# DLRM tower: the Gram products of each sample in a 32-column strip of the TensorE array

**Profile.** How to read it: one execution, slowest core, us unless ns; L and a number is a source line. 1 busy time by engine, 2 the same in 40 slices (tenths; PEclk the granted TensorE clock), 3 DMA queues, 4 the chain that set the end, 5 groups by cost and what they waited for, 6 DMA issues and landing times. The chain is left out here.

```text
span 661.9 us, 5889 instructions
## 1 busy us (share of the span) xinstructions
PE 433.5 (65%) x2179; PEld 334.2 (50%) x2179; DVE 257.4 (39%) x451; ACT 207.5 (31%) x345; POOL 289.2 (44%) x300
## 2 busy tenths in 40 slices
PE   6753288438393958919485491975839377676898
PEld 4542177427282646717345461653726354453777
DVE  7752266245251716318261441813716020202311
ACT  4420224232240423405042231432404242424443
POOL 7877710726445071452707246063452727072000
PEclk9987579859586886969779697796969879796989
DMA  8911221212121110212202021031110101020000
GB/s 227 253 49 52 55 57 32 56 28 65 32 60 45 36 51 23 71 44 46 55 20 70 20 57 48 16 72 32 44 45 14 52 20 52 8 54 20 1 1 1
DMA packets 23204, 32.77 MB, mean 50 GB/s; under 512 B 6643, under 2 KB 16502, under 8 KB 23176
## 3 DMA queue, kind: packets, MB, share of 16 engines
q0 software_dynamic: 9344, 19.16, 11.0%
q1 hardware_dynamic: 13832, 13.24, 8.4%
HBM read 32.36 MB, written 0.01 MB: 49 GB/s over the span
## 5 line engine op out<-in xcount | busy, mean ns | idle before, releaser
L357 POOL DMA_INDIRECT gat<-in_tbl,idx x288 | 283.3, 984 | 309.6 <-PE front L390 166.3
L443 PE MATMUL gram<-ct 128*128 128x108 f32 x1024 | 143.0, 298 | 132.0 <-issue 56.6
L443 PEld LDWEIGHTS gram<-ct 128*128 128x128 f32 x1024 | 136.5, 212 | 137.9 <-ACT z L572 71.8
L677 DVE COPY z<-gram 32x216 f32<-32x216 f32 x128 | 49.1, 384 | 323.9 <-remote 182.9
L669 DVE TENSOR_SCALAR ring<-idb,rowid 125x516 fp32r<-125x516 int32 x192 | 133.3, 743 | 51.8 <-remote 22.6
L416 PE MATMUL prod<-ring,tab_hi 125*128 125x512 f32 x240 | 104.4, 435 | 32.6 <-issue 24.4
L572 ACT COPY z<-gram 32x216 f32<-32x216 f32 x128 | 42.2, 330 | 223.1 <-remote 159.4
L418 PE MATMUL prod<-ring,tab_lo 125*128 125x512 f32 x240 | 100.4, 418 | 0.0
L390 PE MATMUL front<-ident,gat 128*128 128x128 f32 x288 | 56.4, 317 | 47.4 <-issue 21.9
L564 ACT COPY ct<-front 128x512 f32<-128x512 f32 (+2 forms) x80 | 74.6, 994 | 9.1 <-issue 3.7
L390 PEld LDWEIGHTS front<-ident,gat 128*128 128x128 f32 x288 | 40.8, 163 | 70.7 <-issue 63.8
(11 more groups left out here) (70 smaller groups left out, 205.5 us busy)
## 6 DMA issues: line engine op xcount, KB each, us to landing
idb<-in_ids_t SPq DMA_DIRECT2D x24, 258.0 KB
gat<-in_tbl,idx POOLq DMA_INDIRECT x288
oh<-in_tbl SPq DMA_DIRECT2D x3, 448.0 KB
oh<-in_dense_t SPq DMA_DIRECT2D x4, 256.0 KB
gat<-in_tbl SPq DMA_DIRECT2D x2, 448.0 KB
h<-in_tbl SPq DMA_DIRECT2D x2, 448.0 KB
w1z<-in_w SPq DMA_DIRECT2D x1, 702.0 KB
w2s<-in_w SPq DMA_DIRECT2D x1, 512.0 KB
```

Of the source, the lines that this page charges most:

```text
L357: nc.gpsimd.indirect_dma_start(out=gat[:, t % GS, i, :], out_offset=None, in_=tables[f][:, :], in_offset=bass.IndirectOffsetOnAxis(ap=idx[ ...
L443: ins = nc.tensor.matmul(gram[:, c % 2, i, 0:SPG * NF].rearrange("p (j f) -> p j f", j=SPG), four.rearrange("p j f -> p (j f)"), four[:, : ...
L677: ins = nc.vector.tensor_copy(z1[QUAD * j:QUAD * (j + 1), c * CG:(c + 1) * CG, :], gram[QUAD * j:QUAD * (j + 1), c % 2, :, NF * j:NF * (j ...
```

**Starting point.**

| what | before |
|---|---|
| median of 3 runs | 662.15 us (658.36 to 670.45) |
| profiled execution: its own time, its span | 663.69 us, 661.9 us |
| granted TensorE clock, mean share of full speed | 0.814 |
| PE busy (matmul) | 433.5 us, 65%, 2179 instructions |
| PEld busy (weight load) | 334.2 us, 50%, 2179 |
| DVE busy | 257.4 us, 39%, 451 |
| ACT busy | 207.5 us, 31%, 345 |
| POOL busy (GpSimd) | 289.2 us, 44%, 300 |
| instruction DMA queues | 18 packets, 0.29 MB and 10 packets, 0.08 MB |

**Task.**

```python
e = jnp.stack([tbl_0[ids[:, 0]], ..., tbl_25[ids[:, 25]]], axis=1)      # 2048 x 26 x 128
combined = jnp.concatenate([e, r_dense_x[:, None, :]], axis=1)          # 2048 x 27 x 128
interact = jnp.einsum('bfd,bgd->bfg', combined, combined)
z = interact[:, _TRIU_I, _TRIU_J]                                       # i < j: 351 per sample
h = jnp.concatenate([z, r_dense_x], axis=1)
h = jnp.maximum(h @ W_top1 + b_top1, 0.0)     # 479 -> 512
h = jnp.maximum(h @ W_top2 + b_top2, 0.0)     # 512 -> 256
y = h @ W_top3                                # 256 -> 1
```

**Patch.** Before, one matmul multiplies the 128 columns of four samples by their 108 used columns, and only the four 27x27 blocks on the diagonal are copied: two copies of 32 partitions by ACT and two by VectorE per chunk. After, there is one matmul per sample, 27 columns by 27, whose result goes to partitions 32j to 32j+26. A chunk's products lie in one PSUM bank of four in turn, before in two banks, of two sets in turn. One copy of all 128 partitions takes a chunk out: ACT the even chunks, VectorE the odd ones.

```diff
-        gram = psum("gram", [P, 2, CG, P])
+        gram = psum("gram", [P, 4, SB])
+        def gram_bank(n):
+            return gram[:, n % 4, 0:CG * NF].rearrange("p (i f) -> p i f", f=NF)
@@ TensorE, gram_chunk
-                if n >= 2:
-                    pe.wait_ge(gram_act, n - 1)
-                    pe.wait_ge(gram_dve, n - 1)
+                if n >= 4:
+                    pe.wait_ge(gram_dve if c % 2 else gram_act, GC // 2 * (t - 1) + c // 2 + 1)
                 for i in range(CG):
-                    four = ct[:, t % 2, c * CG + i, :, :]
-                    ins = nc.tensor.matmul(gram[:, c % 2, i, 0:SPG * NF].rearrange("p (j f) -> p j f", j=SPG),
-                                           four.rearrange("p j f -> p (j f)"), four[:, :, 0:NF], start=True, stop=True)
+                    for j in range(SPG):
+                        one = ct[:, t % 2, c * CG + i, j, 0:NF]
+                        ins = nc.tensor.matmul(gram_bank(n)[QUAD * j:QUAD * j + NF, i, :], one, one, start=True, stop=True)
                 ins.then_inc(gram_done, 1)
@@ ScalarE, copy_gram (now called for even c only)
-                for j in (0, 1):
-                    ins = nc.scalar.copy(z1[QUAD * j:QUAD * (j + 1), c * CG:(c + 1) * CG, :],
-                                         gram[QUAD * j:QUAD * (j + 1), c % 2, :, NF * j:NF * (j + 1)])
-                ins.then_inc(gram_act, 1)
+                nc.scalar.copy(z1[:, c * CG:(c + 1) * CG, :], gram_bank(GC * t + c)).then_inc(gram_act, 1)
@@ VectorE, copy_gram (now called for odd c only)
-                for j in (2, 3):
-                    ins = nc.vector.tensor_copy(z1[QUAD * j:QUAD * (j + 1), c * CG:(c + 1) * CG, :],
-                                                gram[QUAD * j:QUAD * (j + 1), c % 2, :, NF * j:NF * (j + 1)])
-                ins.then_inc(gram_dve, 1)
+                nc.vector.tensor_copy(z1[:, c * CG:(c + 1) * CG, :], gram_bank(GC * t + c)).then_inc(gram_dve, 1)
@@ VectorE, pick_pairs
-                dve.wait_ge(gram_act, GC * (t + 1))
-                dve.wait_ge(gram_dve, GC * (t + 1))
+                dve.wait_ge(gram_act, GC // 2 * (t + 1))
+                dve.wait_ge(gram_dve, GC // 2 * (t + 1))
```

More of the change, by code:

```diff
@@ L200, in build @@
         prod = psum("prod", [P, SB])
-        gram = psum("gram", [P, 2, CG, P])
+        gram = psum("gram", [P, 4, SB])
         back = psum("back", [P, SB])
         tail_banks = [front[:, i, :, :].rearrange("p f s -> p (f s)") for i in range(2)]
-        tail_banks += [gram[:, i, 4 * k:4 * k + 4, :].rearrange("p g s -> p (g s)") for i in range(2) for k in range(2)]
+        tail_banks += [gram[:, i, :] for i in range(4)]
         tail_banks += [front[:, 0, 1:TCH, :].rearrange("p f s -> p (f s)")]
@@ L275, in spread_ids @@
         def spread_ids(m):
-            return gram[:, m % 4 // 2, 4 * (m % 2):4 * (m % 2) + 4, :].rearrange("p g s -> p (g s)")
+            return gram[:, m % 4, :]
+        def gram_bank(n):
+            return gram[:, n % 4, 0:CG * NF].rearrange("p (i f) -> p i f", f=NF)
         def products_home(b, m):
@@ L633, in _ @@
                         place_columns(*q)
-                    elif kind == "G":
+                    elif kind == "G" and q[1] % 2 == 0:
                         copy_gram(*q)
@@ L673, in copy_gram @@
                 dve.wait_ge(gram_done, GC * t + c + 1)
-                if c == 0 and t > 0:
+                if c == 1 and t > 0:
                     dve.wait_ge(z1_turned, t)
-                for j in (2, 3):
-                    ins = nc.vector.tensor_copy(z1[QUAD * j:QUAD * (j + 1), c * CG:(c + 1) * CG, :],
-                                                gram[QUAD * j:QUAD * (j + 1), c % 2, :, NF * j:NF * (j + 1)])
-                ins.then_inc(gram_dve, 1)
+                nc.vector.tensor_copy(z1[:, c * CG:(c + 1) * CG, :], gram_bank(GC * t + c)).then_inc(gram_dve, 1)
             def pick_pairs(t):
-                dve.wait_ge(gram_act, GC * (t + 1))
-                dve.wait_ge(gram_dve, GC * (t + 1))
+                dve.wait_ge(gram_act, GC // 2 * (t + 1))
+                dve.wait_ge(gram_dve, GC // 2 * (t + 1))
                 if t > 0:
@@ L727, in _ @@
                 for c in range(GC):
-                    copy_gram(t, c)
+                    if c % 2:
+                        copy_gram(t, c)
                     if ahead_of(t)[c]:
```

**After the run.** The edit cost 4.9% of the run time.

| what | before | after |
|---|---|---|
| median of 10 runs | 661.2 us (654.91 to 670.45) | 690.96 us (687.13 to 694.13) |
| ratio to before | 1 | 1.0487 (95% interval 1.045 to 1.0524) |
| span of the profiled execution | 661.9 us | 688.3 us |
| granted TensorE clock, mean | 0.814 | 0.742 |
| PE busy, matmul instructions | 433.5 us, 2179 | 387.0 us, 5251 |

The account below looks back on a forecast made before the run. The prediction took TensorE's late instructions during gathers, tile by tile, as the bound. Adding 112 us for 13 tiles with gathers behind them and some 12 us for the others gave 786 us; predicted 785, range 705 to 865.

Parts of the forecast that it names:

- What sets the pace: Gathers of tile t+2 start once TensorE has transposed tile t; TensorE's instructions were read as arriving late while gathers are issued.
- What is left over after a burst: Gram chunks of a tile remaining after the gathers: about 2.8 of 4 with the change, against about 0.7 before.
- The price of a pair: Time of one 27-column weight load and matmul: between a quarter and all of 120 ns, say 55 ns.
- 8.6 us more for each of 13 tiles: Tiles with gathers behind them: left-over Gram pairs take 9.9 us against 1.3, 112 us in all.
- a left-over of 0.7 chunk: Gram work of a tile in the kernel before still waiting after the gathers, counted as 1.3 us.
- 12 us more in the tiles without a burst behind them: Tiles without gathers behind them: about 6 us more each, some 12 us together.
- Copies and banks count for nothing: VectorE's copies fall from 128 to 32, counted as nothing; four banks remove short waits of about 1 us.
- The strongest way to the other side: Overlapping strips give 25 ns pairs; if copies cause the stall, banks save about 3 us a tile: 625 us. Faster: 0.06.
- the forecast of slower: Whole kernel slower by over 2%, given a chance of 0.89.

**Why the prediction was wrong.**

The main cause of the measured outcome: while GpSimd issues a tile's gathers, TensorE starts only some 80 to 100 pairs of weight load and matmul in 25.5 us (a burst: from the tile's first gather to 3.3 us after its last), about as many with 27 columns as with 108, and the change raises the Gram pairs of a tile from 64 to 256. About 160 to 190 of them are left over when the burst ends and delay the transposes that release the next burst, by 2.7 us on the mean of 12 tiles, 32.4 us in all. With the gathers left out, the changed kernel took 376.9 us and the kernel before 432.2: without bursts the change is a gain of 55 us.

- *What sets the pace (the gathers of tile t+2 wait for the transposes of tile t, and TensorE lacks instructions during the burst)*: right in what it does to the time, and no longer only inferred. The number of pairs per burst is nearly the same for wide pairs, narrow pairs, half as many narrow pairs, and a mixture: 67 to 90, 79 to 98, 80 to 111 and 81 to 104. What differs between these is the size and the number of the matmuls that wait. A gain of 55 us without bursts and a drop to 573 us when the gathers wait for the Gram products rule out that the narrow products are dear by themselves. Not right is that the instructions arrive late: in the tile at 363 us, 157 pairs ran at once before any packet of TensorE's instruction queue had come since the burst began, so their instructions were on the chip while TensorE crawled. The Trainium skill, "Runtime: NRT & Kernel Launch", section "Instruction fetch mechanics", says that each engine fetches its instructions in blocks of 16 KiB through a DMA queue while it runs, and that the cost is mostly hidden. The trace agrees on the blocks (41 packets and 0.67 MB on the instruction queue, against 18 and 0.29 MB), and it does not contradict the hidden cost: of the 278.0 us that TensorE stood in front of Gram matmuls, 264.5 lie in bursts; outside them five waits of 1.5 to 2.4 us, 9 us in all, each end 1.4 us behind the landing of such a packet.
- *What is left over after a burst (2.8 of 4 chunks, 179 pairs)*: right, 159 to 193 in the 13 traced tiles with a burst of their own, 178 on the mean.
- *The price of a pair (55 ns, between 29 and 120)*: this is the step that failed. Outside bursts 256 pairs take 2.63 us, 10.3 ns each, below the lower bound of 29. That bound scaled a wide pair by its columns, as if pairs ran one after the other. In one traced tile the left-over 190 pairs took 4.25 us, of which 1.64 were another wait for instructions, not 9.9; in the eight tiles whose left-over pairs ran with no other matmul between, 159 to 191 pairs took 2.3 to 4.5 us, 3.4 on the mean. With 3.4 in place of 9.9 the prediction's own sum gives 701 us instead of 786. The Trainium skill, "TensorEngine Tiling (Array Packing)", section "Tiling Modes", says that tiles of the array can execute weight loads and matmuls in parallel; the 10.3 ns agree with it, but no run here has the same pairs in a single strip.
- *8.6 us more for each of 13 tiles*: it was 2.7 us for each of 12. Nearly all of that is the price. A second miss goes the other way: the kernel before was given a left-over of 0.7 chunk in every tile, but in 7 of these 12 tiles all 64 pairs were done in the burst, with one to eight later matmuls behind them, and the other five left 8 to 16 pairs.
- *12 us more in the tiles without a burst behind them*: wrong in sign. At 2.63 against 7.67 us a tile's Gram products are cheaper without a burst; the stretch behind the last burst became 0.8 us shorter, and the second burst began 5.2 us earlier.
- *Copies and banks count for nothing*: the first half held. VectorE and ACT lost 40.6 and 34.2 us of busy time, and no wait of TensorE ends with a copy of Gram results any more, yet the kernel lost time: as far as the traces show, those waits had only covered the missing instructions. What the banks alone are worth was not tried.
- *The strongest way to the other side (pairs at 25 ns and a stall that comes from the copies)*: its first half was true, more than that; its second half was not, and without it the forecast of slower held.

It stays open what holds back instructions that are already on the chip during a burst: the gathers' traffic, their number of descriptors, or the generation of these by GpSimd. This was not tried.

**What to carry to other kernels.**

Before an instruction is split into several smaller ones, look at which idle times of the engine end with "issue" in the middle of a chunk, and what else moves data then: in this kernel, where TensorE was already short of instructions there, their number counted and not their size. Count the instructions per stretch in both traces; a number that stays the same while the work changes points to a limit on starting them. Before calling it late fetching, look in the DMA records for packets of the instruction queue in that stretch: in the tile shown there were none. What helped here was to place most of the short instructions outside the burst: one wait that held the gathers back brought the changed kernel from 691 to 573 us, and the kernel before from 646 to 583.

**What the runs showed of the hardware.**

Narrow fp32 products in the four column strips in turn run at 10.3 ns per pair of weight load and matmul, against 120 ns for a 128x108 pair that gives four samples at once: per sample 21 ns against 60, since each sample takes two pairs and a wide group takes two as well. Mixing wide pairs with tiny ones of 27 columns by 1 costs some 0.13 us at each change: a group of two wide and six tiny pairs repeats every 0.56 us, where the pairs alone would need 0.30 by the figures above (an estimate).

While gathers are issued, TensorE's instructions start in portions at a fixed step. In the 13 later bursts of the changed kernel, from 8 us behind a burst's start, there are 226 distances from one portion to the next: 149 lie between 0.69 and 0.76 us, and 76 at 1.4 us, twice that. Of the 239 portions 146 are a single instruction, and all but one have at most eight. The step is not the 1.25 us from one gather to the next, and no run shows where it comes from.

In the starved bursts the granted clock is lower too: 0.54 to 0.73 in the 12 bursts after, 0.73 to 0.89 before. Behind a burst, in which TensorE was mostly idle, it works at first at the lower of its two levels, 1.2 GHz; the changed kernel's one-hot matmuls show it by the distance of their starts, 0.43 us, and 0.23 once the clock has risen:

```profile
346.56 0.63 PE L420 MATMUL prod<-ring,tab_hi 125*128 125x512 f32 x1
346.99 0.63 PE L422 MATMUL prod<-ring,tab_lo 125*128 125x512 f32 x1
...
350.58 0.40 PE L420 MATMUL prod<-ring,tab_hi 125*128 125x512 f32 x1
350.82 0.40 PE L422 MATMUL prod<-ring,tab_lo 125*128 125x512 f32 x1
```

That explains little of the loss: over the 12 stretches between bursts the mean granted clock is 0.82 in both kernels. With two levels, 0.82 means 36% of the time at the lower one, 56 us before and 68 after; half of the difference, 6 of the 32.4 us, is the most that it can have cost (an estimate).
